# An attention and mixture-of-experts layer on eight cores: its task order and PSUM banks as written text instead of a list scheduler's result

**Profiler page.** One profiled execution on the slowest core, in us unless ns is written; L12 is line 12 of the kernel. 1 busy time (PEld: TensorE's weight loads), 2 busy tenths in 40 slices (PEclk: granted clock), 3 DMA queues, 4 the chain that ended last, 5 costly groups with the idle time before them and its releaser, 6 DMA issues.

```text
span 145.5 us, 4688 instructions; the slowest of 8 cores (142.0 to 145.5 us)
## 1 busy us (share of the span) xinstructions
PE 133.5 (92%) x1710; PEld 102.9 (71%) x1710; DVE 107.8 (74%) x350; ACT 84.7 (58%) x225; POOL 60.5 (42%) x132
## 2 busy tenths in 40 slices
...
GB/s 93 175 179 380 137 225 286 300 327 329 376 90 0 5 0 2 5 0 5 2 5 0 5 0 5 0 5 0 2 5 0 5 2 5 0 2 25 0 5 18
DMA packets 3767, 10.91 MB, mean 75 GB/s; under 512 B 416, under 2 KB 1440, under 8 KB 3744
## 3 DMA queue, kind: packets, MB, share of 16 engines
...
HBM read 10.47 MB, written 0.13 MB: 73 GB/s over the span
## 4 chain that ended last, share of the span: by engine, by line
PE 62%; DVE 14%; DMA 8%; issue 7%; POOL 5%; DVEq 1%; SPq 1%; POOLq 0%
PE ring L958 41%; PE acc L958 13%; DMA two<-two_in 8%; PE ring L1200 3%; DVE masked L1302 2%; PE ring L1002 2%; DVE loose_w L1471 2%; POOL rstd L721 1%; PE ring L1156 1%; DVE pmax L1305 1%; PE ring L1068 1%; POOL ktab L728 1%; POOL qmax L761 1%; POOL prek L751 1%; POOL roped L767 1%
## 5 line engine op out<-in xcount | busy, mean ns | idle before, releaser
L865 ACT ACTIVATE prob<-ring 128x512 f32<-128x512 f32 (+3 forms) x96 | 37.2, 517 | 7.9 <-PE ring L958 7.8
L1305 DVE TENSOR_REDUCE pmax<-ring 128x1 f32<-128x512 f32 x48 | 31.5, 682 | 2.2 <-PE ring L958 2.1
L779 POOL TENSOR_SCALAR_AFFINE_SELECT prob<-prob 128x64 f32<-128x64 f32 x64 | 15.3, 256 | 24.9 <-ACT prob L865 23.8
L958 PE MATMUL ring<-kst,qmax 128*128 128x512 f32 (+1 forms) x80 | 24.5, 406 | 0.0
L958 PE MATMUL ring<-qsc,kst 128*128 128x512 f32 (+3 forms) x96 | 24.1, 360 | 0.1
L1302 DVE CUSTOM_DVE_ANT_0 masked<-ring,two 128x256 f32<-128x256 f32 (+1 forms) x32 | 17.4, 550 | 7.2 <-PE ring L958 7.0
L958 PEld LDWEIGHTS ring<-qsc,kst 128*128 128x128 f32 x96 | 16.2, 188 | 4.2 <-DVE pmax L1305 0.5
L958 PE MATMUL acc<-prob,vext 128*9 128x128 f32 (+7 forms) x768 | 19.0, 242 | 0.0
L958 PEld LDWEIGHTS acc<-prob,vext 128*9 128x9 f32 x768 | 14.8, 91 | 4.0 <-issue 3.0
L958 PEld LDWEIGHTS ring<-kst,qmax 128*128 128x128 f32 x80 | 14.2, 195 | 4.1 <-issue 1.2
L958 PE MATMUL ring<-wC,xT 128*128 128x128 f32 x68 | 11.3, 340 | 4.2 <-DMA xT<-xT_in 3.6
...
## 6 DMA issues: line engine op xcount, KB each, us to landing
...
xT<-xT_in SPq DMA_DIRECT2D x4, 256.0 KB, 10.5
...
```

The lines of the kernel that those rows point to most:

```text
L779: pool.affine_select(out=own, in_=own, compare_op=ALU.is_ge, fill=0.0, base=NCORES - 1, pattern=[[0, HG], [NCORES, STEP]], channel_multipl ...
L865: act.activation(prob[:, u % NPROB, :, col0(u):], scores[:, :, col0(u):], ACT.Exp, scale=SCALE).then_inc(read_sem("scores", u), 1)
L958: return nc.tensor.matmul(o, a, b, start=start, stop=stop, skip_group_check=True)
L1305: dve.tensor_reduce(found, bank("max", q)[:, 0:w], AX, ALU.max).then_inc(read_sem("max", q), 1)
```

**Timings so far.**

| What | Value |
| --- | --- |
| time, median of 3 runs | 146.21 us (145.73 to 146.22) |
| profiled execution, span of the slowest core | 145.5 us (the eight cores: 142.0 to 145.5) |
| TensorE busy | 133.5 us (92%), 1710 products |
| VectorE busy | 107.8 us (74%) |
| ScalarE busy | 84.7 us (58%) |
| GpSimd busy | 60.5 us (42%) |
| the chain that ended last | TensorE 62%, VectorE 14%, DMA 8%, issue 7%, GpSimd 5% |

**Reference program.**

```python
# x: 1 x 2048 x 128; 16 heads of width 8; 32 experts of width 128, 4 chosen; a shared expert of width 512
def attention(x, W_Q, W_K, W_V, W_O):
    Q, K, V = proj(W_Q), proj(W_K), proj(W_V)
    Q, K = _apply_rope(Q, cos, sin), _apply_rope(K, cos, sin)
    scores = einsum('bhsd,bhtd->bhst', Q, K) / sqrt(8)
    scores = where(causal, scores, -inf)
    attn = softmax(scores)
    return (attn @ V, heads joined) @ W_O.T

def ffn(x, ...):
    scores = softmax(flat @ router_w.T + router_bias)
    topk_scores, topk_idx = top_k(scores, 4)
    topk_scores = topk_scores / topk_scores.sum()
    h = silu(flat @ gate_w) * (flat @ up_w)          # per expert
    out = sum over the 4 chosen of topk_scores * (h @ down_w)
    return out + silu(flat @ sgate_w.T) * (flat @ sup_w.T) @ sdown_w.T

x = x + attention(layernorm(x), ...)
x = x + ffn(layernorm(x), ...)
```

**Modification.**

`works()` (the table of costs and dependences), `read_by()`, `plan()` and its priorities are gone. The order of the tasks on each engine stands as text, with the PSUM bank behind the @ for each task of TensorE; `order_of()` parses it and `ring_uses()` counts the uses of each bank. The tasks themselves, their instructions and the buffers stay as they are. The order is another one than `plan()` gave. The text of TensorE is complete here, that of the others is cut.

```diff
-def works():
...
-def plan():
...
-PATIENCE = 0.084
-ORDER, USE, BANK, BEFORE, ENDED = plan()
+PE_ORDER = """
+center@6 K:0@6 rows:0,0@6 rows:0,1@0 K:1@1 rows:0,2@6 V:1@2 K:2@3 rows:0,3@2 V:2@0 K:3@4 K:4@1 rows:1,0@6 rows:1,1@0 rows:1,2@3 rows:1,3@2 max:0@6
+max:1@5 rows:2,0@0 max:2@3 rows:2,1@6 max:3@0 max:4@2 max:5@4 max:6@3 V:3@5 max:7@6 rows:2,2@0 max:8@2 rows:2,3@4 max:9@3 V:4@5 rows:3,0@6 max:10@0
+max:11@2 m:0@3 max:12@4 rows:3,1@5 rows:3,2@6 scores:0@0 scores:1@3 max:13@5 max:14@2 scores:2@1 scores:3@6 rows:3,3@4 scores:4@0 scores:5@5 max:15@3
+max:16@1 max:17@2 max:18@6 scores:6@0 max:19@3 m:1@5 av:0 scores:7@1 max:20@2 scores:8@6 scores:9@5 max:21@0 max:22@1 rows:4,0@3 max:23@2 scores:10@6
+max:24@4 scores:11@0 rows:4,1@5 scores:12@1 m:2@3 scores:13@6 max:25@2 max:26@0 scores:14@1 av:1 max:27@4 scores:15@2 scores:16@3 max:28@6 scores:17@0
+max:29@1 max:30@2 scores:18@4 m:3@5 max:31@6 scores:19@3 max:32@0 av:2 av:3 max:33@6 scores:20@1 max:34@4 scores:21@5 max:35@2 scores:22@0 max:36@3
+scores:23@6 scores:24@1 max:37@5 scores:25@0 out:0@6 max:38@4 scores:26@2 scores:27@1 av:4 av:5 out:1@0 scores:28@5 scores:29@2 max:39@3 max:40@6
+scores:30@4 max:41@1 scores:31@0 rows:4,2@5 max:42@2 m:4@3 out:2@6 max:43@0 max:44@4 max:45@1 av:6 av:7 scores:32@0 max:46@2 scores:33@3 out:3@4
+scores:34@5 max:47@6 max:48@1 scores:35@0 scores:36@2 rows:4,3@3 max:49@6 scores:37@4 aT:0@0 max:50@5 scores:38@1 scores:39@2 max:51@6 max:52@4 y:0@0
+max:53@5 scores:40@3 av:8 av:9 scores:41@6 max:54@4 max:55@0 scores:42@1 max:56@5 scores:43@2 scores:44@6 max:57@3 x2T:0@4 m:5@1 scores:45@0 max:58@2
+max:59@4 lg:0@6 scores:46@5 sgate:0@0 scores:47@6 scores:48@1 max:60@5 scores:49@2 max:61@6 scores:50@3 max:62@4 scores:51@1 av:10 max:63@6
+scores:52@2 count:0@1 scores:53@3 max:64@4 max:65@0 scores:54@1 rank:0@2 scores:55@6 scores:56@5 sup:0@3 scores:57@2 before:0@6 scores:58@4 max:66@0
+max:67@1 max:68@6 max:69@5 max:70@2 m:6@3 scores:59@4 scores:60@0 av:11 av:12 scores:61@6 scores:62@3 max:71@0 scores:63@1 scores:64@4 scores:65@5
+scores:66@6 max:72@2 scores:67@1 gather:0,0@0 scores:68@3 max:73@4 max:74@2 scores:69@6 max:75@5 scores:70@0 max:76@1 av:13 max:77@6 scores:71@0
+number:0@2 scores:72@3 max:78@4 scores:73@1 scores:74@5 scores:75@0 max:79@6 out:4@2 gu:0,0@3 av:14 gu:0,1@6 av:15 scores:76@1 scores:77@0 m:7@2
+gather:0,1@3 wT:0@1 part:6@0 scores:78@4 scores:79@1 scores:80@2 scores:81@5 rpT:0@3 scores:82@4 scores:83@6 turned:0,0@1 scores:84@0 scores:85@2
+scores:86@3 scores:87@5 scores:88@4 scores:89@1 scores:90@6 av:16 gu:0,2@0 av:17 scores:91@1 hT:0,0@2 out:5@6 hT:0,1@3 scores:92@4 over:0@5
+scores:93@1 out:6@2 scores:94@6 scores:95@4 av:18 av:19 av:20 down:0,0@6 out:7@0 gather:0,2@1 overw:0@2 aT:1@0 turned:0,1@3 hT:0,2@6 y:1@0 gu:0,3@1
+gu:0,4@6 down:0,1@0 down:0,2@3 x2T:1@4 part:0@1 hT:0,3@0 lg:1@2 sgate:1@4 down:0,3@0 gu:0,5@5 rank:1@6 count:1@2 part:1@3 hT:0,4@6 turned:0,2@1
+before:1@2 sup:1@3 part:2@0 hT:0,5@2 gather:1,0@4 part:3@5 number:1@1 rpT:1@6 down:0,4@0 gu:1,0@2 gu:1,1@4 down:0,5@3 part:4@0 hT:1,0@6 sdown hT:1,1@6
+gather:1,1@1 wT:1@2 over:1@3 down:1,0@4 gu:1,2@1 gu:1,3@5 turned:1,0@0 part:5@6 gather:1,2@1 turned:1,1@2 hT:1,2@0 combine:0 hT:1,3@1 overw:1@3
+down:1,1@0 down:1,2@4 gu:1,4@5 down:1,3@6 gu:1,5@4 hT:1,4@5 combine:1 turned:1,2@0 combine:2 hT:1,5@6 combine:3 down:1,4@0 down:1,5@6 combine:4
+combine:5
+"""
+ACT_ORDER = """
+center hi:0 rows:0,0 V:1 rows:0,1 hi:1 V:2 rows:0,2 hi:2 rows:0,3 rows:1,0 rows:1,1 rows:1,2 rows:1,3 rows:2,0 const rows:2,1 hi:3 V:3 rows:2,2
+rows:2,3 V:4 rows:3,0 m:0 rows:3,1 rows:3,2 exp:0 exp:1 exp:2 exp:3 exp:4 exp:5 hi:4 m:1 exp:6 exp:7 rows:3,3 exp:8 exp:9 rows:4,0 exp:10 exp:11
...
+DVE_ORDER = """
+stats:0 rope:0 stats:1 sum:0 stats:2 stats:3 rope:1 sum:1 rope:2 sum:2 stats:4 rope:3 max:0 max:1 max:2 max:3 max:4 max:5 max:6 whole:0,0 max:7
+whole:0,1 max:8 whole:0,2 max:9 spread:0 rope:4 max:10 max:11 max:12 whole:1,0 max:13 whole:1,1 max:14 whole:1,2 max:15 spread:1 max:16 max:17 max:18
+max:19 whole:2,0 max:20 whole:2,1 max:21 whole:2,2 max:22 max:23 max:24 whole:3,0 max:25 whole:3,1 max:26 whole:3,2 max:27 max:28 max:29 max:30 max:31
...
+POOL_ORDER = """
+zero rstd:0 scale:0 rstd:1 lo:0 queries:0 scale:1 rstd:2 scale:2 rstd:3 queries:1 scale:3 lo:1 lo:2 sum:3 rstd:4 scale:4 queries:2 lo:3 sum:4 causal:0
+queries:3 causal:1 causal:2 causal:3 queries:4 causal:4 lo:4 causal:5 causal:6 causal:7 causal:8 spread:2 causal:9 causal:10 causal:11 spread:3
+causal:12 causal:13 causal:14 causal:15 causal:16 causal:17 queries:5 causal:18 causal:19 causal:20 causal:21 causal:22 causal:23 causal:24 causal:25
...
+def order_of(text):
+
+    order, banks = [], {}
+    for word in text.split():
+        what, _, b = word.partition("@")
+        name, _, numbers = what.partition(":")
+        task = (name, *(int(n) for n in numbers.split(",") if n))
+        order.append(task)
+        if b:
+            banks[task] = int(b)
+    return order, banks
+
+
+ORDER = {}
+ORDER["pe"], BANK = order_of(PE_ORDER)
+ORDER["act"], ORDER["dve"], ORDER["pool"] = (order_of(t)[0] for t in (ACT_ORDER, DVE_ORDER, POOL_ORDER))
+
+
+def ring_uses():
+
+    use, before = {}, {}
+    count = [0] * RING
+    for task in ORDER["pe"]:
+        if task[0] not in IN_ACC:
+            use[task], before[task] = len(use), count[BANK[task]]
+            count[BANK[task]] += reads_of(task)
+    return use, before
+
+
+USE, BEFORE = ring_uses()
```

More of the change, by code:

```diff
@@ L140 @@
 COPY_ON = (["dve"] * 6 + ["pool"] * 10, ["act"] * 6 + ["dve"] * 6 + ["pool"] * 4)
-COPY_COST = dict(dve=0.45, act=0.6, pool=1.1)
 SIDE = dict(x2T=("act", "act"), rpT=("dve", "act"), wT=("dve", "act"), overw=("dve", "act"), gather=("dve", "act"), turned=("dve", "act"),
             Y=("dve", "act"))
-def works():
[L149 to L257, removed]
-        on("pe", 0.45, ("over", a), ("dve", ("cover", a, 6)), (SIDE["rpT"][a], ("rpT", a)))
-        on("pe", 0.23, ("overw", a), ("dve", ("cover", a, 4)), (SIDE["wT"][a], ("wT", a)))
-        on(SIDE["overw"][a], 0.1, ("overw", a), ("pe", ("overw", a)))
-        on("dve", 0.6, ("loose", a), ("pe", ("over", a)), *[("pe", ("gather", 0, 2)), ("pool", ("sw", 0, 2))] * a)
-        for b in range(OVER):
-            e = COPY_ON[a][b]
-            on(e, COPY_COST[e] + 0.3 * (b == COPY_ON[a].index(e)), ("copy", a, b), ("dve", ("number", a)),
-               ("pe", ("down", 0, FIXED + b // 8) if a else ("scores", LAST_KEYS[b])))
-        for q in range(QUARTERS):
-            i = QUARTERS * a + q
-            placed = ("dve", ("fixed", a, q) if q < 2 else ("loose", a))
-            on("pe", 0.47, ("gather", a, q), placed, ("dve", ("x2l", a)))
-            before = ("pe", ("gu", (i - 2) // QUARTERS, 2 * ((i - 2) % QUARTERS) + 1))
-            on(SIDE["gather"][a], 0.5 if SIDE["gather"][a] == "act" else 0.6, ("gather", a, q), ("pe", ("gather", a, q)), *[before] * (i >= 2))
-            on("pool", 1.03, ("sw", a, q), placed, ("dve", ("route", a, ROUTE - 1)) if q < 2 else (SIDE["overw"][a], ("overw", a)),
-               *[("pe", ("turned", 0, q))] * a)
-            on("pe", 0.44, ("turned", a, q), ("pool", ("sw", a, q)))
-            on(SIDE["turned"][a], 0.5 if SIDE["turned"][a] == "act" else 0.6, ("turned", a, q), ("pe", ("turned", a, q)), *[("pe", ("part", 2 * q + 1))] * a)
-        for h in range(PAIRS):
-            q, k = h // 2, PAIRS * a + h
-            copies = [(COPY_ON[a][b], ("copy", a, b)) for b in range(8 * (h - FIXED), 8 * (h - FIXED) + 8)] if h >= FIXED else []
-            two = divmod(k - 2, PAIRS)
-            on("pe", 0.9, ("gu", a, h), (SIDE["gather"][a], ("gather", a, q)), *copies, at=WHOLE)
-            on("act", 0.27, ("tanh", a, h), ("pe", ("gu", a, h)), *[("pe", ("hT", *two))] * (k >= 2), *[("act", ("stanh", a))] * a)
-            if a == 0:
-                on("dve", 0.33, ("half", a, h), ("act", ("tanh", a, h)))
-            on("dve", 0.33, ("hidden", a, h), ("act", ("tanh", a, h)) if a else ("dve", ("half", a, h)))
-            on("pe", 0.23, ("hT", a, h), ("dve", ("hidden", a, h)))
-            on("dve", 0.33, ("hT", a, h), ("pe", ("hT", a, h)), *[("pe", ("down", *two))] * (k >= 2))
-            on("pe", 0.46, ("down", a, h), ("dve", ("hT", a, h)))
-            used = ("pe", ("part", two[1]) if two[0] == 0 else ("combine", two[1]))
-            on(SIDE["Y"][a], 0.27 if SIDE["Y"][a] == "act" else 0.33, ("Y", a, h), ("pe", ("down", a, h)), *[used] * (k >= 2))
-            weighted = [(SIDE["Y"][a], ("Y", a, h)), (SIDE["turned"][a], ("turned", a, q))]
-            if a == 0:
-                on("pe", 0.45, ("part", h), *weighted)
-                on("dve", 0.2, ("add", h), ("pe", ("part", h)))
-            else:
-                on("pe", 0.45, ("combine", h), *weighted, ("pe", ("sdown",)))
-    on("dve", 0.2, ("end",), ("pe", ("combine", PAIRS - 1)))
-    return todo
@@ L301, in reads_of @@
 def reads_of(task):
     return dict(K=3, V=CT, m=HG).get(task[0], 1)
-def read_by(task):
-    name = task[0]
```

(143 more changed lines are left out.)

4 lines of the change are left out of this document (added), and 10 rows, old and new, of tables (FAVOUR, URGENT).

**Predicted.** TensorE was taken to bound the kernel from about 31 us on. From 146.2 us, 3.6 for vanished stretches and 1.5 for the start came off and 1.1 was given back: 142.2 us, between 139.4 and 145.0.

**Outcome.** Run time went down by 4.8%.

The changed kernel takes 139.56 us (median of 4 runs, 138.83 to 140.29) against 146.22 us; the ratio to the kernel before is 0.952 (95% interval 0.947 to 0.957), that is 7.0 us of 146.2. The gain is 1.7 times the one forecast.

What follows compares the result with a forecast made beforehand.

Steps and rivals of the forecast that it cites:

- The main cause: Attention values, experts' gate and up, down: 18 of 36 narrow-tile stretches on TensorE disappear, 0.2 us each, 3.6 us saved.
- The start: 20 to 31 us: new GpSimd order helps the 1.9 us hole before the second key tile's transposes, 1.5 us saved.
- the 1.1 us given back: 38.8 to 60 us: nearly full VectorE holds TensorE back and a fixed order stalls on real durations; about 1.1 us lost.
- The tail: Last 13.5 us: 2.3 us of idle remain, the last chain is unchanged, so nothing was taken.
- The way to a slower kernel: Attention phases: later first maxima and full VectorE make TensorE wait, eating the saving; 147.5 us, chance of slower 0.07.

Runs made afterwards that it cites:

- the splice: Order of the kernel before on all four engines up to its first eight score tasks, then the changed kernel's order and banks; 142.17 us, ratio 0.968.

**Why the prediction was right in direction and too small.**

**The main cause, right.** The prediction said that TensorE bounds the kernel, that each stretch of narrow-tile products (values, gate and up, down, which use 9 or 32 columns of the array) costs it time at entry and exit, and that 18 of 36 stretches vanish. That is the main cause: the new order has joints, places where two narrow tasks stand side by side, and with 18 of them split again by a task between and all else left, the kernel takes 143.8 us instead of 139.6, 4.4 us by the ratios (0.982 against 0.952), or 62% of the gain. TensorE is then busy 128.6 us instead of 124.0 (medians of the cores at full clock; the kernel before has 131.2) and waits no more. The term was priced at 0.2 us a stretch, 3.6 us in all; 4.4 is 3.4 to 5.3 by the intervals, so the size holds within the noise. The count was rougher than it looked: small routing tasks that the prediction took for full-tile ones have narrow products too. Counted product by product, the changes of form fell from 87 to 58 and the splits brought them to 86. That is 0.16 us a change, or 0.32 for going in and out.

The Trainium skill, TensorEngine Tiling (Array Packing), Key Properties, says that changing the tiling mode drains TensorE. The traces agree in direction: the changes of form cost 0.16 us each on average here, and one split pair measured by itself 0.32 us for in and out, with no wait in the profile.

**The start: right to count it, its reason incomplete.** The prediction took 1.5 us for a hole of 1.9 us before the second key tile's transposes. With the old order put back up to the first eight score tasks the kernel takes 142.2 us, 2.4 us by the ratios (0.968 against 0.952; 1.4 to 3.4 by the intervals). Idle time as such did not fall: TensorE waits 4.1 us for the queries' low halves in the new start. What the prediction read past is that the hole was followed by a fall of the clock on some cores. The row of 20 to 31 us already showed 0.86; at 1.2 GHz the sixteen products after the hole took 3.39 us, on a core at 2.4 GHz 1.97, 1.4 us apart, and the metric is the slowest core. On cores at full clock the new start is worth 1.4 us, close to the 1.5 forecast, of which up to 0.9 may be a wait for the exponentials that came in with the splice; the other 0.9 or so comes from the longest core, which had a fallen clock in 34 of 35 executions with the old start and in 1 of 16 with the new one.

The Trainium skill, TensorE: Matmul & The Clock Gate, What's actually happening, says that TensorE's clock is set by how busy it has been recently. The trace agrees in part: on one core the clock fell to 1.2 GHz behind the hole of 1.9 us, on another with the same hole it stayed at 2.4.

**The step that failed: the 1.1 us given back.** The prediction held that VectorE, busy 20.06 of 21.2 us between 38.8 and 60 us, would keep TensorE from outrunning it, and that a written order would stall on real durations; for this it took 1.1 us off the gain. The time shows no such loss. With the old start and the split joints both put back and everything else of the new order kept, the kernel takes 0.998 of the time before (0.995 to 1.002), that is between 0.8 us faster and 0.3 us slower; 1.1 us slower lies outside. Of the three terms of the sum this is the only one that its interval rules out; the other two were low by 0.8 and 0.9 us at the medians. The stalls themselves did come: from 30 us on TensorE idles 3.9 us at full clock instead of 3.1. But its busy time fell by 7.2 us, more than the 4.6 that the split joints gave back. With both parts put back it is still 1.3 us under the kernel before (129.9 against 131.2) at nearly the same number of changes of form, which offsets the idle time. What in the new order brings this was not isolated. VectorE still had a little room: it is busy 20.79 us in that stretch, against 19.96 on an undisturbed core before, with 351 products of TensorE instead of 333.

**The tail, right.** Nothing was taken for it: 2.6 us of idle in the last 13.5 us against 2.3 before.

**What closes the account.** The two parts measured alone add up: 4.4 + 2.4 = 6.8 of 7.0 us, and with both taken back at once the kernel takes 146.2 us, as before.

**What stays open.** Joints can't be had alone. Ten joined in the kernel before by moving one to five tasks aside made it slower, 148.2 us (ratio 1.012, 1.002 to 1.021), with by estimate 2.3 to 3.0 us less in changes of form and 4 to 5 us more in waits and stalls. And eleven tasks of the new order moved past a joint without splitting it gave 142.1 us, no better than splitting there (142.4). There TensorE is busy 125.4 us, 1.4 more than in the changed kernel, with no change of form added; so some of the 4.4 us of the split joints may be displacement too, and 0.16 us a change is rather an upper bound, for places where nothing waits. That the new order as a whole makes room for its joints is argued from these two runs, and what exactly makes the room was not isolated. The way to a slower kernel that the prediction named, late first maxima that starve VectorE, came only in its first half: the first product of the maxima starts at 24.25 us (median of the cores) instead of 23.23, but the first score product at 33.1 us instead of 35.2.
